# Decoder, cross attention and experts on one core: low halves shared between VectorE and GpSimd, the first expert's operands split earlier, the last expert's norms spread out

## The diff under test

In the decoder, VectorE subtracts the low halves of hidden tiles 4 to 7 at the end of a body, after the norm `norm1`; POOL keeps tiles 0 to 3. The last bodies of the cross attention make the high halves of all the first expert's blocks and of its second weights, four weight sums spread over two bodies, and the block sums, high and low halves of the first pair's tokens (POOL subtracts). For the later pairs POOL takes three of the seven low halves from VectorE. In the last expert POOL adds the bias in two operations for each tile, and ACT scales half of the normed tiles. To make room, several buffers share space (`spare`, `stage`).

```diff
# decoder, VectorE
+        def hidden_low(n, m):
+            dve.wait_ge(h_h.sem, h_h.after(n - 1, m + 1))
+            dve.wait_ge(h_f.sem, h_f.after(n - 1, m + 1))
+            if m == KF // 2:
+                dve.wait_ge(Y_ps.sem, Y_ps.after(n - 2))
+            dve.tensor_tensor(hT[1][:, m, :], h32[:, m % NH32, :], hT[0][:, m, :], ALU.subtract)\
+               .then_inc(h_l[1].sem, 1)
...
                     norm1(n + 2, group(g, 2))
+            if back:
+                for m in range(KF // 2, KF):
+                    hidden_low(n, m)
# decoder, GpSimd
                 hidden_low(n, 3)
-                hidden_low(n, 4)
-                hidden_low(n, 5)
-                hidden_low(n, 6)
-                hidden_low(n, 7)
# cross attention, ScalarE
+            if n == NG + 1:
+                first_pair_high(6)
+                first_pair_high(4)
+                second_weights_high()
+            if n == NG + 2:
+                first_weights_high(7)
+                first_weights_high(5)
+                first_weights_high(6)
...
+            if n == NG + 2:
+                first_weights_high(3)
# cross attention, VectorE
+            if n == NG + 2:
+                first_weights_sum(6)
             if has(n - 3):
                 last_low(n - 3, 0)
...
+            if n == NG + 2:
+                first_weights_sum(3)
+                first_weights_low(5)
...
+            if n == NG + 1:
+                first_weights_sum(7)
+                first_weights_sum(5)
...
             if has(n - 3):
                 router_chosen(n - 3)
-            if n == NG + 2:
-                first_expert_sums()
# cross attention, GpSimd
+            if n == NG + 2:
+                first_pair_sum(5)
+                first_pair_sum(7)
             if has(n - 3):
                 hidden_low(n - 3, 0)
...
                 hidden_low(n - 3, 3)
+            if n == NG + 2:
+                for p in (3, 1, 2):
+                    first_pair_low(p)
+                first_pair_sum(6)
+                first_pair_sum(4)
+                for p in (5, 7, 6, 4):
+                    first_pair_low(p)
# experts, ScalarE
+        def scale(pair, tile):
+            wait(act, steps, pair)
+            wait(act, z_out, pair - 1)
+            n = pair * PT + tile
+            act.activation(z[:, tile, :], x[:, n, :], ACT.Identity, bias=shift[:, tile:tile + 1],
+                           scale=root[NEWTON % 2][:, tile:tile + 1]).then_inc(z_in[1].sem, 1)
...
+            if e == E - 1 and pair > 0 and i == 3:
+                for tile in range(TT):
+                    scale(pair - 1, tile)
...
-            if r == 0:
-                for j in range(4):
-                    second_weights_high(0, j)
+        for tile in range(TT):
+            scale(NP - 1, tile)
# experts, VectorE
-            for u in ((), (0, 1, 2), (3, 4, 5), (6, 7))[i]:
+            for u in ((), (0, 1, 2), (3, 4, 5), (6, 7))[i] if e < E - 1 else ():
                 bias(r // NI, u)
...
+                if i == 3:
+                    for tile in range(TT, PT):
+                        scale(pair - 1, tile)
# experts, GpSimd
+        def bias(pair, u):
...
+            pool.tensor_tensor(scaled[:, :], b2[(E - 1) % 2][:, 0, :], weight[:, at:at + 1].to_broadcast([P, D]), ALU.mult)\
+                .then_inc(bias_last.sem, 1)
+            wait(pool, bias_last, pair, 2 * u + 1)
+            pool.tensor_tensor(x[:, n, :], x[:, n, :], scaled[:, :], ALU.add).then_inc(bias_last.sem, 1)
...
             for j in range(4):
                 low(r, j)
+            if e == E - 1:
+                for u in (2 * i, 2 * i + 1):
+                    bias(pair, u)
```

More of the change, by code:

```diff
@@ L66, in part_from_wait, with __init__, upto, wait @@
     engine.sem_inc(gate, 1)
+class Count:
+    def __init__(self, sem, per, unit=1, spent=None):
+        self.sem, self.start = (spent.sem, spent.after(L * NG - 1)) if spent else (sem, 0)
+        self.per, self.unit = per, unit
+    def upto(self, n, k=None):
+        return self.start + (n * self.per + (self.per if k is None else k)) * self.unit
+def wait(engine, count, n, k=None):
+    if n >= 0 and count.upto(n, k) > count.start:
+        engine.wait_ge(count.sem, count.upto(n, k))
 def split_matmuls(pe, out, stat, mov, tiles, hold_open=False):
@@ L186, in decoder @@
     NRAW = 4
-    w_raw = [sb(f"w_raw{i}", [P, CH], F32) for i in range(NRAW)]
+    w_raw = [shared["stage"].rearrange("p k n -> p (k n)")[:, i * CH:(i + 1) * CH] for i in range(NRAW)]
     w_half = [sb(f"w_half{i}", [P, CH * NCH], F16) for i in range(2)]
@@ L193, in decoder @@
         at += k * cols
-    rows = sb("rows", [P, 3, D], F32)
+    NH32 = 4
+    rows = shared["spare"][:, NH32 * GT:NH32 * GT + 3 * D].rearrange("p (i n) -> p i n", i=3)
     cols = sb("cols", [P, 20], F32)
@@ L559, in shrunk @@
                 pe.wait_ge(h_h.sem, h_h.after(n - 2))
-                pe.wait_ge(h_l.sem, h_l.after(n - 2))
+                for s in h_l:
+                    pe.wait_ge(s.sem, s.after(n - 2))
             split_matmuls(pe, bank[:, 0:D], lambda h, kk: hT[h][:, kk, t * P:(t + 1) * P],
@@ L781, in gelu @@
             act.wait_ge(H_ps.sem, H_ps.after(n - 1, m + 1))
-            act.wait_ge(h_l.sem, h_l.after(n - 1, m - NH32 + 1))
+            if m >= NH32:
+                act.wait_ge(h_l[0].sem, h_l[0].after(n - 1, m - NH32 + 1))
+            else:
+                act.wait_ge(h_l[1].sem, h_l[1].after(n - 2, m + 1))
             act.activation(h32[:, m % NH32, :], tile(kind, "H", m)[:, :], ACT.Gelu,
@@ L902, in _ @@
     def _(dve):
-        for s in (w_lo, qb_ready, ln1_steps, z1, xl1, mx_in, rd_in, on_in, ol, xo, ln2_steps, z2, xl2, y_x):
+        for s in (w_lo, qb_ready, ln1_steps, z1, xl1, mx_in, rd_in, on_in, ol, xo, ln2_steps, z2, xl2, y_x, h_l[1]):
             dve.sem_inc(s.sem, s.credit())
@@ L1071, in _ @@
     def _(pool):
-        for s in (v_in, qk_l, h_l, xb1, xb2):
+        for s in (v_in, qk_l, h_l[0], xb1, xb2):
             pool.sem_inc(s.sem, s.credit())
@@ L1211, in cross @@
     A = first_weight_blocks(shared)
-    A_ORDER = (2, 1, 4)
+    A_ORDER = (2, 1, 4, 7, 5, 6, 3)
+    w2_even = shared["VS16"].rearrange("p (h n) -> p h n", h=2)
+    B, xB = pair_blocks(shared), [first_pair_half(shared, h) for h in range(2)]
+    spent = shared["spent"]
+    x_sum, x_hi = Count(None, 4, 1, spent["xf1"]), Count(None, PRODUCTS, 1, spent["xh1"])
+    x_lo = [Count(None, len(X_LOW[i]), 1, spent[name]) for i, name in enumerate(("xl1", "xl2"))]
     R = len(W)
@@ L1652, in first_expert, with first_weights_high, second_weights_high, first_pair_high @@
             act.wait_ge(s_e_raw[0], 16)
-            for p in A_ORDER:
-                act.activation(expert_half(shared, 0)[:, p - 1, :], A[p], ACT.Copy, scale=WS).then_inc(s_e_hi, 1)
+            for p in A_ORDER[0:3]:
+                first_weights_high(p)
+        def first_weights_high(p):
+            if p in (7, 5, 6, 3):
+                act.wait_ge(s_e_sum, (7, 5, 6, 3).index(p) + 1)
+            act.activation(expert_half(shared, 0)[:, p - 1, :], A[p], ACT.Copy, scale=WS).then_inc(s_e_hi, 1)
+        def second_weights_high():
+            act.wait_ge(s_e_raw[1], 16)
+            act.activation(w2_even[:, 0], expert_raw(shared, 1), ACT.Copy, scale=WS)
+        def first_pair_high(p):
+            if p in X_SUM:
+                wait(act, x_sum, 0, X_SUM[p])
+            else:
+                act.wait_ge(shared["first_x"], 16)
+            act.activation(xB[0][:, p - 1, :], B[p], ACT.Copy).then_inc(x_hi.sem, 1)
         for n in BODIES:
@@ L1711, in _ @@
                 outputs_high(n - 1, 1)
+            if n == NG:
+                first_pair_high(1)
+                first_pair_high(2)
             if has(n):
@@ L1891, in router_weights, with first_weights_low, first_weights_sum @@
                                       power[:, t:t + 1, :], scale, None, ALU.mult)
[L1893 to L1900, removed]
-            dve.wait_ge(s_e_raw[0], 16)
[L1902 to L1907, removed]
+        def first_weights_low(p):
+            i = A_ORDER.index(p)
+            dve.wait_ge(s_e_hi, i + 1)
+            dve.scalar_tensor_tensor(expert_half(shared, 1)[:, p - 1, :], A[p], WS, expert_half(shared, 0)[:, p - 1, :],
+                                     ALU.mult, ALU.subtract).then_inc(s_e_lo, 1)
+        def first_weights_sum(p):
+            dve.wait_ge(s_e_raw[0], 16)
+            i = (7, 5, 6, 3).index(p)
+            if i > 0:
+                dve.wait_ge(s_e_sum, i)
+            if p in (6, 3):
+                dve.wait_ge(s_e_lo, {6: 2, 3: 1}[p])
+            first_weight_sum(dve, A, p).then_inc(s_e_sum, 1)
         for n in BODIES:
@@ L2011, in hidden_low, with first_pair_sum, first_pair_low @@
             pool.tensor_tensor(hT[1][:, m, :], h32[:, m, :], hT[0][:, m, :], ALU.subtract).then_inc(h_l.sem, 1)
+        def first_pair_sum(p):
+            if p == 5:
+                pool.wait_ge(O_ps.sem, O_ps.after(NG - 1))
```

(169 more changed lines are left out.)

53 lines of the change are left out of this document (19 added, 34 removed).

## What the kernel has to compute

```python
x = _layernorm(x + attn(x))    # decoder: 4 layers of the next two lines, causal attention with slopes
#   x = x + mha(layer_norm(x))                                   # 16 heads of 16
#   x = x + gelu(layer_norm(x) @ ffn1_w.T + b) @ ffn2_w.T + b    # hidden width 1024, exact gelu
x = _layernorm(x + xattn(x, ctx))   # cross attention over 120 context rows, relu feed-forward 512
# experts: 8 of hidden width 1024, the two best by the router, softmax of their logits as weights
h = gelu(einsum('td,edh->eth', x, W1) + b1)
out = einsum('etd,te->td', einsum('eth,ehd->etd', h, W2) + b2, weights)
x = _layernorm(x + out)
```

## Where the time went without the edit

| what | value |
|---|---|
| time, median of three | 3588.39 us |
| the profiled execution: its own time, its span | 3585.7 us, 3584.1 us |
| granted PE clock, mean | 0.973 |
| busy: PE, DVE, ACT, POOL | 3325.9, 2662.9, 2344.8, 1505.6 us |
| a decoder stretch of 200 us, 800 to 1000 us: PE, DVE, ACT, POOL busy | 193.22, 134.11, 146.97, 80.02 us |
| end of the cross attention and start of the experts, 2240 to 2330 us (90 us): PE, DVE, POOL busy; granted clock | 58.30, 70.61, 34.83 us; 0.79 |
| the bulk of the experts, 2480 to 3000 us (520 us): PE, DVE busy | 519.21, 437.07 us |
| the last 34 us, 3550 to 3584 us: PE, DVE busy | 18.36, 26.14 us |

### One profiled run, no edit

The page is one execution under the profiler, slowest core; times in us unless marked ns, Lnnn a source line. Parts: engine busy times, 40 slices in busy tenths (PEclk is TensorE's granted clock), DMA queues, the critical chain, the costliest instruction groups (busy, mean ns, idle before and its releaser), DMA issues. The chain is left out here.

```text
span 3584.1 us, 90173 instructions
## 1 busy us (share of the span) xinstructions
PE 3325.9 (93%) x36704; PEld 2316.1 (65%) x36704; DVE 2662.9 (74%) x5168; ACT 2344.8 (65%) x3525; POOL 1505.6 (42%) x1356
## 2 busy tenths in 40 slices
PE   5899999999999999999994888699999999999997
PEld 3667676676767666676762555466666666666665
DVE  4766667676676767667635897798888888888888
ACT  4677777767677776767762675566666665666654
POOL 1343333434333343433334552354454444445443
PEclk8999999999999999999996999799999999999999
DMA  3100111101111011100102212100000000000001
GB/s 120 42 28 29 40 49 36 38 29 40 40 45 33 24 37 52 45 29 29 35 5 75 66 63 74 51 24 26 1 26 26 1 26 1 26 1 26 1 13 36
DMA packets 102762, 124.54 MB, mean 35 GB/s; under 512 B 17648, under 2 KB 90608, under 8 KB 100080
## 3 DMA queue, kind: packets, MB, share of 16 engines
q1 hardware_dynamic: 102352, 118.78, 10.0%
HBM read 50.13 MB, written 8.39 MB: 16 GB/s over the span
## 5 line engine op out<-in xcount | busy, mean ns | idle before, releaser
L2582 POOL TENSOR_TENSOR e_hT<-e_h,e_hT 128x512 f16<-128x512 f32 x512 | 615.0, 1203 | 648.0 <-ACT e_hT L2348 625.3
L2342 ACT ACTIVATE e_h<-e_h,e_b 128x512 f32<-128x512 f32 x512 | 365.4, 714 | 436.6 <-DVE e_h L2434 436.6
L984 DVE TENSOR_REDUCE mx<-maxima_pair 128x4 f16<-128x1024 f32 (+1 forms) x384 | 470.2, 1225 | 239.7 <-PE maxima_pair L483 237.2
L75 PE MATMUL bank<-xT,w_half 128*128 128x512 f16 x2304 | 533.0, 382 | 3.9 <-DVE xT L927 3.9
L790 ACT ACTIVATE PR<-scores_pair 128x1024 f32<-128x1024 f32 x384 | 392.5, 1022 | 126.1 <-PE scores_pair L500 117.8
L1087 POOL TENSOR_TENSOR QK<-qk,QK 128x512 f16<-128x512 f32 x128 | 148.3, 1159 | 629.9 <-ACT qk L722 433.3
L1094 POOL TENSOR_TENSOR hT<-h,hT 128x512 f16<-128x512 f32 x256 | 296.4, 1159 | 260.3 <-ACT hT L777 222.3
L2280 PE MATMUL bank<-VS,e_hT 128*128 128x256 f16 x3072 | 389.0, 273 | 9.5 <-DVE VS L2393 5.7
L2280 PE MATMUL bank<-e_w,e_hT 128*128 128x256 f16 x3072 | 390.3, 274 | 1.2 <-POOL e_hT L2582 1.0
L2280 PEld LDWEIGHTS bank<-VS,e_hT 128*128 128x128 f16 x3072 | 299.9, 98 | 117.3 <-POOL e_hT L2582 7.1
L75 PEld LDWEIGHTS bank<-xT,w_half 128*128 128x128 f16 x2304 | 215.9, 98 | 244.4 <-issue 9.5
(11 more groups left out here) (199 smaller groups left out, 6867.1 us busy)
## 6 DMA issues: line engine op xcount, KB each, us to landing
QS<-QK SPq DMA_DIRECT2D x240, 128.0 KB, 2.1
KS<-QK SPq DMA_DIRECT2D x192, 128.0 KB, 2.1
PR<-in_expert_weights SPq DMA_DIRECT2D x16, 1024.0 KB, 4.9
w_raw<-in_weights SPq DMA_DIRECT2D x48, 256.0 KB, 3.6
c_x<-in_x SPq DMA_DIRECT2D x8, 512.0 KB, 4.0
xT_f<-c_xT SPq DMA_DIRECT2D x8, 512.0 KB, 3.7
stage<-xT_f SPq DMA_DIRECT2D x4, 1024.0 KB, 5.8
out<-stage SPq DMA_DIRECT2D x8, 512.0 KB, 3.1
```

Of the source, the lines that this page charges most:

```text
L75: last = pe.matmul(out, stat(a, k), mov(b, k), start=(k == 0 and n == 0), stop=(k == tiles - 1 and n == 2))
L984: dve.tensor_reduce(out, src, AX.X, ALU.max, negate=True).then_inc(mx_in.sem, 1)
L2342: act.activation(h32[r % 2][:, j, :], h32[r % 2][:, j, :], ACT.Gelu, bias=b1[:, e, m:m + 1], scale=1.0 / WS)\
L2582: pool.tensor_tensor(hT[r % 2][1][:, f, part], h32[r % 2][:, j, :], hT[r % 2][0][:, f, part], ALU.subtract)\
```

## On the chip

Change in run time: -1.3%.

The kernel after takes 3543.1 us (median of four runs, 3537.01 to 3547.45), against 3588.22 us for the kernel before in the same comparison (3587.18 to 3588.78). The ratio is 0.9873, 95% interval 0.9855 to 0.9892: 39 to 52 us faster.

What follows compares the result with a forecast made beforehand. PE runs near full and loses time only to short waits, so the waits were summed: 15 + 11 + 7 = 33 us off 3588.4 gives 3555 us, 3526 to 3584 in eight of ten.

Steps and rivals of the forecast that it cites:

- The decoder's term: Decoder, 32 bodies: with low halves 4 to 7 off POOL the norm's stalls go and PE waits less for On, 15 us.
- most of the wait for On could go; I count half, 15 us: Decoder: VectorE reaches the maxima some 1.0 us earlier; half of 31.0 us counted, since weight splits crowd VectorE at layer changes.
- The start of the experts: Second products wait for VS's low half; the first pair split earlier and weight sums off the router's chain give 11 us.
- 14 us less 3 us for POOL's new subtractions: Start of the experts: 14 us gained, less 3 us because POOL's new subtractions slow small VectorE steps there.
- The last expert: PE waits 13.0 us for e_h; bias off VectorE and half the scaling on ACT remove 6 us, plus 1 us at the end.
- The 1 us forecast for the very end: Last expert: 1 us gained at the very end, beside the 6 us from the wait for e_h.
- The way to the other side: Decoder: VectorE waits for ACT's last gelu, delaying On 1 us in 29 bodies, 2 us more per weight change: 3600 us; slower 0.07.

## Looking back

### Why the prediction was right, and where its terms were off

The forecast was a sum of 33 us (15 from the decoder, 11 from the start of the experts, 7 from the last expert), 3555 us; 3543.1 us was measured. Side and mechanism were right. The decoder's term was mis-sized, and so was the start of the experts, the other way. That the sum came within 12 us is therefore partly luck: in the traces of the two kernels the decoder gave 31.7 us, twice its term, and the first second product of the experts came 1.5 us later instead of 11 us earlier, counted from the cross attention's first step.

**The main cause.** PE waited 31.0 us in the decoder for On (the attention's output, divided by its softmax sums), about 1.07 us in each of 29 bodies, since VectorE came late out of a norm in which POOL's subtractions of low halves stalled it. With four of POOL's eight subtractions given to VectorE, the wait is 0.2 us. The decoder's part alone took 3553.51 us against 3590.45 us, 37 us off. That the stalls are the cause is shown by a run in which POOL did four idle subtractions at the old place while VectorE kept the four real ones: four small steps of the norm in the body read took 1.09 to 1.14 us again, PE waited 103.7 us for On, and the kernel took 3707.61 us.

**The step that was mis-sized: "most of the wait for On could go; I count half, 15 us".** The forecast put VectorE 1.0 us earlier at the maxima, which is nearly the wait of 1.07 us, and then halved it because weight splits crowd VectorE where layers change. In the body read VectorE reached the maxima 1.4 us earlier, more than the wait: the four stalled steps were gone, and its own four subtractions took 2.50 us together, not the forecast 2.8 us. All of the wait went: 31.0 to 0.2 us, and the decoder got 31.7 us shorter in the trace. The crowding has its own wait, for the maxima (32.8 us in 16 waits), which is the same before and after, so it was no reason to halve the other.

**The start of the experts, forecast 11 us.** The forecast was 14 us less 3 us for POOL's new subtractions in the cross attention's end. In the kernel with the whole change but the decoder's part, the first second product came 7.9 us earlier, counted from the cross attention's first step. The interval from the first product to the second shrank from 21.3 to 15.8 us in the kernel after, not to the forecast 11. VectorE makes the low half of VS behind the round's additions, and now side by side with three subtractions of POOL; it takes 5.36 us, where it took 3.03 us before. That this is the same kind of stall as in the decoder is read from the two engines' rows alone; no run takes POOL's subtractions away there. The end of the cross attention paid: from the first to the last router logits it took 218.7 us instead of 214.1 us in the kernel after. There POOL's subtractions and VectorE's splits of the weights run side by side (three splits took 3.92 us, before 1.89 us), and VectorE's residual comes behind them and behind two of the new weight sums (2.60 us). PE's waits there for VectorE's normed x show it: in the kernel after 29.3 us in seven, the longest 11.8 us, and before

```profile
PE bank L1349 <- DVE x L1783: 25.0, 7, 7.5
```

The forecast allowed 3 us for this; it cost 4.6 us. The first product of the experts then follows the last router logits 3.2 us later instead of 7.5 us, and 6.7 us were lost earlier from another source, told below.

**The last expert, forecast 7 us.** The stretch from expert 7's last first-product to the end went from 193.7 to 184.4 us. The waits for e_h in it, 10.2 us in three, are gone; 3.8 us of waiting for POOL's low halves came in. With the bias put back on VectorE the stretch took 186.6 us, so the bias that the forecast named first carries 2 to 3 us, and the norm spread over rounds and shared with ACT carries the larger part. Not all of the 9.3 us is waiting: PE was busy for 170.84 us before and 167.86 us after, with 1179 matmul records in both, at a mean granted clock of 0.95 and 0.97 in the stretch. The 1 us forecast for the very end did not come: from PE's last matmul to the end it took 12.6 us, before 12.1 us. And PE's last 48 matmuls, behind a wait for POOL of 2.48 us (before 0.23 us), took 7.08 us at a granted clock of 0.76, before 5.41 us at 1.00.

**The way to the other side** was that VectorE would stand waiting for ACT's last gelu in each body. It did not: in the body read, its four subtractions ran through in 2.50 us.

**Why the parts do not add up to the whole.** The decoder's part alone is worth 37 us (31 to 42) and the rest alone 19 us (13 to 23); together that is more than the 45 us measured (39 to 52), though the intervals leave room for it. The trace of the kernel after lost 6.7 us in the first stretch of the cross attention, in code that the change leaves as it was: the first router logits came 160.9 us after the cross attention's first step, before 154.1 us. There the granted clock of PE fell at another moment and for longer. The view of windows shows it (us, busy time of PE, PEld, DVE, ACT and POOL, then the granted clock), first for the kernel after:

```profile
1928.00:1938.00 10.00, 7.15 (x72) 3.65 (x70) 6.39 (x31) 7.48 (x13) 6.93 (x5) 1.00 0.19 59
1938.00:1958.00 20.00, 15.70 (x138) 11.83 (x136) 14.62 (x28) 9.56 (x17) 6.30 (x6) 0.66 0.22 69
```

and for the kernel with the change but without its decoder part, whose cross attention is the same code and reached those logits after 153.7 us:

```profile
1960.80:1970.80 10.00, 7.54 (x58) 3.45 (x57) 6.43 (x31) 6.27 (x11) 6.89 (x5) 0.83 0.19 59
1970.80:1990.80 20.00, 17.01 (x206) 11.25 (x204) 16.20 (x31) 15.65 (x26) 11.42 (x9) 1.00 0.23 70
```

In the same 20 us PE got through 138 matmuls at a clock of 0.66 (of 2.4 GHz; 1.2 GHz for part of the time), against 206 at 1.00. Before the fall PE had waited 2.40 us and then 1.94 us for the maxima; in the other kernel the clock fell earlier, behind a wait of 2.46 us, and for less time (0.83 in the ten us before). Over six traces those logits came after 153.7 to 160.9 us. Whether this explains all of the spread of the kernel after (3537 to 3547 us), and whether the change makes the fall likelier there, stays open: only one execution of each kernel was traced.

### What to carry to other kernels

Where VectorE's tiny steps take 1.1 us instead of 0.17 us, look for a POOL operation that began just before: moving work from POOL to VectorE can then make VectorE earlier, as here, where four stalls of about 1 us outweighed four subtractions of 0.6 us. Price such a move by the wait of PE behind it, and take that wait whole if VectorE's gain covers it. And do not read a few us from single runs in a stretch where PE waits often, because one stretch of the same code took 7 us longer in one trace than in another, with a fall of the granted clock in it.

### What the runs showed of the hardware that was not expected

The stall goes both ways. In the run with POOL kept busy, a POOL addition that takes 1.28 us undisturbed took 3.35 us: it began at 1018.02 us, behind VectorE's four subtractions, which began at 1017.75 us and ended at 1020.24 us, and it ended 1.13 us after them. The Trainium skill, "SBUF — State Buffer", section "SBUF: two separate sides", says that GpSimd and those VectorE operations that run in a two-port mode or have two inputs in SBUF, the on-chip memory, share a pair of ports as an exclusive lock: the operation that starts first keeps it for the whole instruction and the other is blocked. The rows of that run agree: VectorE's small steps behind a POOL subtraction end within 0.03 us of its end, and POOL's addition ends about its own time after VectorE's subtractions.

A longer wait of PE costs more than itself. With POOL kept busy the decoder took 2038.56 - 1868.00 = 170.6 us more, but the wait for On rose by only 103.5 us. The rest goes with the clock. The view of windows, first the run with POOL kept busy, then the kernel after:

```profile
400.00:800.00 400.00, 371.62 (x5051) 265.23 (x5051) 269.18 (x553) 266.94 (x380) 149.44 (x136) 0.94 0.11 37
```

```profile
400.00:800.00 400.00, 391.79 (x5535) 280.16 (x5536) 269.44 (x604) 297.12 (x424) 123.20 (x129) 0.99 0.12 39
```

A matmul took 371.62 / 5051 = 73.6 ns of PE's busy time at a mean granted clock of 0.94, against 70.8 ns at 0.99; over the some 25,000 matmuls of the decoder that makes about 70 us, an estimate from these two lines. With waits of about 1.07 us in each body, as in the kernel before, the granted clock of the same stretch was 1.00; with waits of 3.5 us in most bodies and up to 4.6 us it was 0.94.
